# A gated feed-forward layer on eight cores: down weights as plain float32 products instead of split pairs

## The chip, the cores and the metric

The kernel runs on all 8 cores of one Trainium2 chip, as one launch. Each core computes 128 of the 1024 rows of the result, so every weight matrix is read by every core, and no core waits for another. The metric is the device time in microseconds of the slowest core. Engines are named as in the profile: PE is TensorE, PEld its weight load, DVE is VectorE, ACT is ScalarE, POOL is GpSimd, SP is the engine that issues most of the transfers.

## The reference, cut to what matters

Eight layers follow one another, each adding to `x`: attention and clustered linear, latent attention and ranked linear, rotary attention and gated feed-forward, linear attention and quantised feed-forward. The change is in the sixth, the gated feed-forward layer (`_L2_ffn_ref`), whose input is the layer norm of `x`:

```python
def _L2_ffn_ref(x, W_gate, W_up, W_down):      # D_MODEL = 512, D_FF = 1376
    xf = x.reshape(-1, x.shape[-1])
    up = jnp.einsum('td,fd->tf', xf, W_up)
    gate = jax.nn.silu(jnp.einsum('td,fd->tf', xf, W_gate))
    h = gate * up
    y = jnp.einsum('tf,df->td', h, W_down)
    return y.reshape(out_shape)
...
x = x + _L2_ffn_ref(_layernorm(x, axis=-1), L2_ffn_W_gate, L2_ffn_W_up, L2_ffn_W_down)
x = x + _L3_xattn_ref(_layernorm(x, axis=-1), ctx_4096, ctx_4096)
x = x + _L3_ffn_ref(_layernorm(x, axis=-1), L3_ffn_gate_w, ...)
```

Everything is float32. `y` is a product over 1376 hidden features, which the kernel takes in 11 blocks: ten of 128 and one of 96.

## The kernel before

**Tiling.** A core holds its 128 rows of `x` (`m.x_own`, 128 x 512) in SBUF throughout. The 1376 hidden features are worked in three chunks `c` of 512, 512 and 352 columns, which hold 4, 4 and 3 of the 11 blocks.

**Steps and their order.** `gated_feedforward` writes one list of steps, `schedule`, and each engine walks the same list and does its own part of each step:

```python
schedule = [("gate", 0), ("up", 0), ("gate", 1), ("up", 1), ("turn", 0), ("gate", 2), ("up", 2), ("turn", 1), ("down", 0), ("down", 1), ("turn", 2), ("down", 2)]
```

In `gate` and `up` PE multiplies the turned rows by the weights into a PSUM bank; ACT takes the silu of the gate (L1418) and DVE multiplies it by `up` into `hid` (L1437). In `turn` PE transposes the chunk's blocks of `hid` into PSUM (L1478), and they are copied to SBUF. In `down` PE multiplies the turned blocks by the down weights and sums all 11 blocks in one bank, `y_ps`. At the end DVE adds `y_ps` to `m.x_own` (L1447) and normalises the rows (`normalise`, L112 on), which releases the next layer. In `down` DVE also does one piece of the quantised layer's preparation, `scale_zeros` (L1754), after the products of the chunks 0 and 2 have been put in its list.

**Split pairs.** Before, all weights of this layer are multiplied as two rounded parts of the type float32r. `Stream` has 8 buffers (`RAW`) into which SP loads pieces of 128 x 1024 floats, and 4 buffers (`SPLIT`) each for the high and the low part. For a piece ACT copies the raw weights to the rounded high part (`Stream.high`, L222). The low part, raw minus high, is made by two engines (`Stream.low`, L230): DVE the first 0.625 of the columns, POOL the rest. These "split" steps run three pieces ahead of the products (`AHEAD`) and are woven into `schedule` by `with_splits`. A raw buffer is loaded again once both low halves of its former piece are made. The turned hidden rows are split too: ACT makes the high part `hTh` (L1423), DVE the low part `hTl` (L1441). A product is then three PE instructions, high by high, high by low, low by high (`split_product`, L253 to L255). `down` waits for `hTl` and for both low halves of its piece.

**What other layers do.** The attention layers multiply loaded pieces without a split (`Stream.plain`, for example L1149 and L1262): the float32 operands go to `pe.matmul` as they are, one call for each block of 128. The output product of a group of heads (L1262) is such a loop: four calls, one for each of the four heads (`HG = 4`).

**After this layer** come linear attention (L1590, L1597) and the quantised feed-forward: 14 tiles `t`, each with a product for the zero points (L1827), 24 products of gate and up (L1841) and, three tiles later, 12 of down (L1855).

Of the kernel before, what the change touches and what calls it, by code (L numbers as in the profile page):

```python
# [15 lines left out]
F32 = mybir.dt.float32  # L16
F32R = mybir.dt.float32r
# [149 lines left out]
class Stream:  # L167
# [72 lines left out]
    def with_splits(self, schedule, pieces, before=0):  # L240
# [5 lines left out]
            splits = [("split", k + AHEAD) for k in ks]  # L246
            out += splits[:before] + [(step, i)] + splits[before:]
        return out


def split_product(pe, ps, x, w, start, stop):

    pe.matmul(ps, x[0], w[0], start=start, stop=False)  # L253
    pe.matmul(ps, x[0], w[1], start=False, stop=False)
    return pe.matmul(ps, x[1], w[0], start=False, stop=stop)  # L255


class Memory:
# [1097 lines left out]
def gated_feedforward(m, beside):  # L1356
# [4 lines left out]
    PER = 512 // P  # L1361
    sil = [m.sb(f"f2_silu_{u}", [P, 512]) for u in range(2)]
    hid = m.sb("f2_hidden", [P, FF])
    hTh, hTl = (m.sb(f"f2_hiddenT_{h}", [P, len(blocks), P], F32R) for h in ("high", "low"))
    g_ps, u_ps, hT_ps, y_ps = m.ps[1:3], m.ps[3:5], m.ps[5:7], m.ps[7]
    S = lambda h: m.sem(f"f2_{h}")
    s_g, s_u, s_sil, s_hid, s_ht, s_hT, s_y = (S(h) for h in ("gate", "up", "silu", "hidden", "hidden_turned", "hiddenT_high", "y"))
    s_hTl, s_scales = S("hiddenT_low"), S("row_scales")


    pairs = lambda c: [blocks[b:min(b + 2, c * PER + PER)] for b in range(c * PER, min(len(blocks), (c + 1) * PER), 2)]
# [6 lines left out]
    def stream():  # L1378
        for step, c in schedule:
            names = pieces(step, c)  # L1380
            for h, name in enumerate(names):
                ends = {"gate": s_g, "up": s_u, "down": s_y}[step]
                used = (ends, c + 1) if h + 1 == len(names) else next_half(m)
                if step == "down":
                    pair = pairs(c)[h]
                    b = c * PER + 2 * h
                    if pair[-1][1] == P:
                        m.stream.add(name, P, len(pair) * D, m.d["f2_down"][:, b * D:(b + len(pair)) * D], used, by_vector=0.625)
                    else:
                        assert len(pair) == 1  # L1390
                        m.stream.add(name, pair[0][1], D, m.d["f2_down_rest"], used, by_vector=0.625)
                else:
                    at, width = chunks[c]
                    first = KT * at + h * KT // 2 * width
                    m.stream.add(name, P, KT // 2 * width, m.d[f"f2_{step}"][:, first:first + KT // 2 * width], used, by_vector=0.625)
        ph.schedule = m.stream.with_splits(schedule, pieces, before=1)
    ph.stream = stream

    def turned_blocks(c, dst):
# [10 lines left out]
    def scalar(act):  # L1410
        def gate(c):
            w = chunks[c][1]
            act.wait_ge(s_g, c + 1)
            if c >= 2:
                act.wait_ge(s_hid, c - 1)
            if c == 0:
                act.wait_ge(s_scales, 1)
            act.activation(sil[c % 2][:, 0:w], g_ps[c % 2][:, 0:w], ACT.Silu, scale=m.rstd[:, 0:1]).then_inc(s_sil, 1)  # L1418

        def turn(c):  # L1420
            act.wait_ge(s_ht, c + 1)
            for dst, src in turned_blocks(c, hTh):
                last = act.activation(dst, src, ACT.Copy)  # L1423
            last.then_inc(s_hT, 1)
        run(ph.schedule, dict(gate=gate, turn=turn, split=lambda k: m.stream.high(act, k)))
    ph.scalar = scalar

    def vector(ve, order):
# [4 lines left out]
        def up(c):  # L1433
# [1 line left out]
            ve.wait_ge(s_sil, c + 1)  # L1435
            ve.wait_ge(s_u, c + 1)
            ve.scalar_tensor_tensor(hid[:, at:at + w], u_ps[c % 2][:, 0:w], m.rstd[:, 0:1], sil[c % 2][:, 0:w], ALU.mult, ALU.mult).then_inc(s_hid, 1)  # L1437
        def turn(c):
            ve.wait_ge(s_hT, c + 1)
            for (low, src), (high, _) in zip(turned_blocks(c, hTl), turned_blocks(c, hTh)):  # L1440
                last = ve.tensor_tensor(low, src, high.bitcast(F32), ALU.subtract)  # L1441
            last.then_inc(s_hTl, 1)
        def down(c):
            beside.beside(ve, c)
        run(ph.schedule, dict(up=up, turn=turn, down=down, split=lambda k: m.stream.low(ve, "vector", k)))
        ve.wait_ge(s_y, len(chunks))
        order.link(ve.tensor_tensor(m.x_own[:, :], m.x_own[:, :], y_ps[:, :], ALU.add))  # L1447
        normalise(m, ve, order, m.xn[:, :], m.x_own[:, :]).then_inc(m.s_xn, 1)
# [6 lines left out]
    def tensor(pe):  # L1455
# [17 lines left out]
        def turn(c):  # L1473
            pe.wait_ge(s_hid, c + 1)
            if c >= 2:
                pe.wait_ge(s_hTl, c - 1)
            for at, (i, rows) in enumerate(blocks[c * PER:(c + 1) * PER]):
                last = pe.transpose(hT_ps[c % 2][0:rows, at * P:(at + 1) * P], hid[:, i:i + rows], m.ident[:, :])  # L1478
            last.then_inc(s_ht, 1)

        def down(c):
            pe.wait_ge(s_hTl, c + 1)
            for h, pair in enumerate(pairs(c)):
                hi, lo = m.stream.parts(pe, f"f2_down{c}_{h}")
                for at, (_, rows) in enumerate(pair):
                    b = c * PER + 2 * h + at
                    cols = slice(at * D, (at + 1) * D)
                    last = split_product(pe, y_ps[:, :], (hTh[0:rows, b, :], hTl[0:rows, b, :]), (hi[0:rows, cols], lo[0:rows, cols]),
                                         b == 0, b == len(blocks) - 1)
                last.then_inc(*((s_y, 1) if h + 1 == len(pairs(c)) else (m.s_half, 1)))  # L1490
        run(ph.schedule, dict(gate=gate, up=up, turn=turn, down=down))
    ph.tensor = tensor
# [556 lines left out]
```

## Time and profile before

| | |
|---|---|
| median of 3 runs | 405.02 us (403.76 to 405.45) |
| the profiled execution, own time | 405.89 us |
| its span on the slowest core (5) | 404.1 us |
| spans of the 8 cores | 396.1 to 404.1 us |
| PE busy | 346.1 us (86%), 1749 instructions |
| DVE busy | 218.8 us (54%) |
| ACT busy | 136.5 us (34%) |
| POOL busy | 101.0 us (25%) |
| gated layer on core 5, from its first product to DVE's add | 292.37 to 326.04 us |

The profile is of one execution. Its numbers are of the slowest core unless another is named; the eight cores run the same program on their own clocks, and their spans differ by up to 8 us. "Busy" is time in which an engine holds an instruction; since matmuls overlap, the distance from start to start says what one costs in a row of them. The granted clock is the share of TensorE's 2.4 GHz that the throttle let through: 1.00 or 0.50, and a mean between them where a stretch has both.

### The profile page before, as it was taken

What the parts mean: (1) busy time and instruction counts of PE and PEld (TensorE: products, weight loads), DVE (VectorE), ACT (ScalarE), POOL (GpSimd) and SP (SyncE); (2) the same over time, 40 slices, a digit from 0 to 9 for tenths busy, and PEclk for the clock granted to TensorE, in tenths of its full rate; (3) what the DMA queues carried; (4) which work ended last, traced back from release to release, by engine and by line L of the source; (5) the groups of instructions that cost most, each with busy time, mean ns of one, the idle gap of its engine ahead of it and who ended that gap; (6) DMA issues with size and microseconds to landing.
All of it is one profiled execution on the core that took longest, in us unless ns stands there. A gap on an engine that the chain in (4) does not pass through costs nothing.

```text
span 404.1 us, 5313 instructions; the slowest of 8 cores (396.1 to 404.1 us)
## 1 busy us (share of the span) xinstructions
PE 346.1 (86%) x1749; PEld 227.9 (56%) x1749; DVE 218.8 (54%) x653; ACT 136.5 (34%) x382; POOL 101.0 (25%) x136
## 2 busy tenths in 40 slices
PE   0699999779999998758899999998699754999995
PEld 0598665655556655334455555564377532777773
DVE  5747843445664445155443344351767955338885
ACT  3444204423434322201121111122366502537771
POOL 2231001212110000000321111110347900257772
PEclk9999989999999999969999999999979965559999
DMA  7999937799999866425659776766448000000000
GB/s 208 231 303 143 209 132 214 270 240 217 284 291 256 288 217 224 121 86 156 210 163 234 265 253 204 212 213 206 158 146 274 0 0 0 2 2 3 2 2 26
DMA packets 21610, 67.35 MB, mean 167 GB/s; under 512 B 3002, under 2 KB 3898, under 8 KB 21576
## 3 DMA queue, kind: packets, MB, share of 16 engines
q1 hardware_dynamic: 18864, 60.59, 47.7%
q0 software_dynamic: 1904, 5.51, 9.1%
q10 hardware_dynamic: 808, 0.84, 0.8%
q8 instruction: 16, 0.26, 0.3%
q14 instruction: 18, 0.15, 0.1%
HBM read 72.17 MB, written 0.26 MB: 179 GB/s over the span
## 4 chain that ended last, share of the span: by engine, by line
PE 76%; DVE 11%; ACT 4%; POOL 4%; issue 3%; DMA 1%; POOLq 0%; DVEq 0%; ACTq 0%
PE bank L1262 14%; PE bank L1149 13%; PE bank L1841 6%; PE bank L1176 6%; PE bank L1251 4%; PE bank L1221 4%; POOL sb_weights_low L230 3%; PE bank L1827 3%; PE bank L901 3%; PE bank L707 2%; PE bank L1855 2%; PE bank L1189 2%; PE bank L1235 2%; PE bank L695 1%; PE bank L55 1%
## 5 line engine op out<-in xcount | busy, mean ns | idle before, releaser
L1149 PE MATMUL bank<-sb_weights,sb_x_normed_turned 128*128 128x512 f32 x128 | 60.2, 598 | 2.6 <-ACT sb_x_normed_turned L313 1.4
L1262 PE MATMUL bank<-sb_weights,sb_heads 128*128 128x512 f32 x128 | 57.7, 594 | 0.8 <-DVE sb_heads L1136 0.8
L930 POOL TENSOR_TENSOR sb_probs<-sb_probs,sb_a_rtotal 128x256 f32<-128x256 f32 (+1 forms) x16 | 10.8, 676 | 133.6 <-DVE sb_a_rtotal L1127 133.6
L1262 PEld LDWEIGHTS bank<-sb_weights,sb_heads 128*128 128x128 f32 x128 | 23.1, 190 | 24.1 <-issue 23.0
L1149 PEld LDWEIGHTS bank<-sb_weights,sb_x_normed_turned 128*128 128x128 f32 x128 | 22.3, 190 | 20.8 <-issue 17.2
L1001 ACT ACTIVATE sb_qT<-bank 128x512 f32<-128x512 f32 x16 | 9.6, 597 | 71.6 <-PE bank L1189 71.6
L230 POOL TENSOR_TENSOR sb_weights_low<-sb_weights,sb_weights_high 128x384 fp32r<-128x384 f32 (+2 forms) x18 | 27.1, 1531 | 16.7 <-ACT sb_weights_high L222 16.7
L1136 DVE COPY sb_heads<-bank 128x512 f32<-128x512 f32 x16 | 11.1, 691 | 35.0 <-PE bank L1251 35.0
L1775 DVE SCALAR_TENSOR_TENSOR sb_f_gate_up<-bank,sb_f_scales,sb_f_gate_up 128x128 f32<-128x128 f32 x56 | 19.4, 346 | 18.9 <-PE bank L1841 11.1
L1841 PE MATMUL bank<-sb_f_x_part,sb_f_w 128*128 128x128 bf16 x336 | 26.8, 250 | 0.0
L1841 PEld LDWEIGHTS bank<-sb_f_x_part,sb_f_w 128*128 128x128 bf16 x336 | 24.6, 115 | 2.6 <-issue 1.9
L230 DVE TENSOR_TENSOR sb_weights_low<-sb_weights,sb_weights_high 128x640 fp32r<-128x640 f32 (+2 forms) x18 | 18.4, 1041 | 5.5 <-ACT sb_weights_high L222 5.0
L951 POOL TENSOR_TENSOR sb_q_rows<-sb_a_q_cos,sb_a_q_sin 128x512 f32<-128x512 f32 x8 | 10.1, 1268 | 39.4 <-DVE sb_a_q_sin L1074 39.4
L1024 ACT ACTIVATE sb_probs<-bank,sb_a_nbias 128x128 f32<-128x128 f32 x32 | 11.3, 366 | 21.0 <-DVE sb_a_nbias L1125 21.0
L1798 DVE SCALAR_TENSOR_TENSOR sb_probs<-bank,sb_f_down_scales,sb_probs 128x128 f32<-128x128 f32 x52 | 16.8, 342 | 1.0 <-PE bank L1855 0.9
L222 ACT ACTIVATE sb_weights_high<-sb_weights 128x1024 fp32r<-128x1024 f32 (+2 forms) x18 | 16.5, 968 | 0.8 <-PE bank L255 0.8
L901 PE MATMUL bank<-sb_weights,sb_ctx_turned_own 128*128 128x256 f32 x64 | 16.6, 413 | 0.0
L685 PE MATMUL bank<-sb_weights_high 128*128 128x512 f32 x12 | 6.9, 576 | 10.7 <-POOL sb_weights_low L474 10.7
L1124 DVE TENSOR_REDUCE sb_a_max<-bank 128x4 f32<-128x512 f32 x8 | 5.5, 692 | 18.7 <-PE bank L1221 18.7
L1119 DVE TENSOR_TENSOR sb_probs<-sb_probs,sb_a_mask 128x256 f32<-128x256 f32 x8 | 3.4, 426 | 22.0 <-ACT sb_probs L1018 22.0
L1176 PE MATMUL bank<-sb_weights,sb_ctx_turned_own 128*128 128x256 f32 x64 | 15.2, 380 | 0.0
L1176 PE MATMUL bank<-sb_weights,sb_a_x_turned_swapped 128*128 128x256 f32 x64 | 15.1, 379 | 0.0
(272 smaller groups left out, 691.6 us busy)
## 6 DMA issues: line engine op xcount, KB each, us to landing
sb_weights<-in_a_w SPq DMA_DIRECT2D x88, 512.0 KB, 5.4
sb_f_w<-in_f_w POOLq DMA_DIRECT2D x7, 768.0 KB, 12.7
sb_weights<-in_f_down SPq DMA_DIRECT2D x5, 512.0 KB, 5.3
sb_weights<-in_f_gate SPq DMA_DIRECT2D x4, 512.0 KB, 4.7
sb_weights<-in_f_up SPq DMA_DIRECT2D x4, 512.0 KB, 4.8
sb_weights<-in_c_w SPq DMA_DIRECT2D x2, 512.0 KB, 9.5
sb_weights<-in_r_w SPq DMA_DIRECT2D x2, 512.0 KB, 5.4
sb_l_x_twice<-in_x SPq DMA_DIRECT2D x3, 256.0 KB, 4.9
```

What stands on the lines that cost most here:

```text
L222: act.activation(self.hi[k % SPLIT][piece.rows, piece.cols], self.raw[n % RAW][piece.rows, piece.cols], ACT.Copy).then_inc(self.s_high, 1)
L230: eng.tensor_tensor(self.lo[k % SPLIT][r, c], self.raw[n % RAW][r, c], self.hi[k % SPLIT][r, c].bitcast(F32), ALU.subtract).then_inc(self. ...
L901: last = pe.matmul(pair_ps[pair][:, at:at + KV], m.ctxT_own[:, k, :], w[:, k * KV:(k + 1) * KV], start=(k == 0), stop=(k == KT - 1))
L1149: last = pe.matmul(q_ps[g][:, :], m.xT[:, k, :], w[:, i * D:(i + 1) * D], start=(k == 0), stop=(k == KT - 1))
L1176: last = pe.matmul(kv_ps[:, 0:KV], rows, w[:, k * KV:(k + 1) * KV], start=(k == 0), stop=(k == KT - 1))
L1221: last = pe.matmul(s_ps[:, at * KEYS:(at + 1) * KEYS], qT[:, b, 2 * hp:2 * hp + 2, :].rearrange("p h r -> p (h r)"), kT[:, 0, b * C:(b + 1 ...
L1251: last = pe.matmul(o_ps[:, b * 256:(b + 1) * 256], lhs, rhs, start=True, stop=True)
L1262: last = pe.matmul(y_ps[:, :], o[:, h, :, :].rearrange("p b r -> p (b r)"), w[:, c], start=(g == 0 and h == 0), stop=(g == G - 1 and h == ...
L1775: gate = ve.scalar_tensor_tensor(a, g_ps[u][:, g * P:(g + 1) * P], sgu[:, 0, t, g:g + 1], a, ALU.mult, ALU.add)
L1798: ins = ve.scalar_tensor_tensor(a, ps, scale, a, ALU.mult, ALU.add)
L1827: pe.matmul(corr_ps[:, 0:2 * P], sz[:, t * P:(t + 1) * P], xs[:, :, :].rearrange("p j t -> p (j t)"), start=True, stop=True).then_inc(s_co ...
L1841: last = pe.matmul(ps[u][:, g * P:(g + 1) * P], w[:, t, c:c + P], xp[i][:, g, :], start=(i == 0), stop=(i == PARTS - 1))
```

## The change

The three steps `turn`, `down` and the split steps of the down weights change; `gate` and `up` stay as they are.

- The six pieces of down weights are added to the stream with `split=False`: no high part on ACT, no low halves on DVE and POOL. `with_splits` gets no pieces for `down`.
- The turned hidden rows are copied once, as float32, by ACT. DVE's `turn` step is gone.
- `down` waits for the copied rows and for the loaded piece, and multiplies each block in one `pe.matmul` of float32 by float32, in place of three of float32r. The raw buffers of down pieces hold the layer's last pieces, so that no load waits for them.

```diff
-    hTh, hTl = (m.sb(f"f2_hiddenT_{h}", [P, len(blocks), P], F32R) for h in ("high", "low"))
+    hT = m.sb("f2_hiddenT", [P, len(blocks), P])
...
-                        m.stream.add(name, P, len(pair) * D, m.d["f2_down"][:, b * D:(b + len(pair)) * D], used, by_vector=0.625)
+                        m.stream.add(name, P, len(pair) * D, m.d["f2_down"][:, b * D:(b + len(pair)) * D], used, split=False)
...
-        ph.schedule = m.stream.with_splits(schedule, pieces, before=1)
+        ph.schedule = m.stream.with_splits(schedule, lambda step, c: [] if step == "down" else pieces(step, c), before=1)
...
-        def turn(c):
-            ve.wait_ge(s_hT, c + 1)
-            for (low, src), (high, _) in zip(turned_blocks(c, hTl), turned_blocks(c, hTh)):
-                last = ve.tensor_tensor(low, src, high.bitcast(F32), ALU.subtract)
-            last.then_inc(s_hTl, 1)
...
         def down(c):
-            pe.wait_ge(s_hTl, c + 1)
+            pe.wait_ge(s_hT, c + 1)
             for h, pair in enumerate(pairs(c)):
-                hi, lo = m.stream.parts(pe, f"f2_down{c}_{h}")
+                w = m.stream.plain(pe, f"f2_down{c}_{h}")
                 for at, (_, rows) in enumerate(pair):
...
-                    last = split_product(pe, y_ps[:, :], (hTh[0:rows, b, :], hTl[0:rows, b, :]), (hi[0:rows, cols], lo[0:rows, cols]),
-                                         b == 0, b == len(blocks) - 1)
+                    last = pe.matmul(y_ps[:, :], hT[0:rows, b, :], w[0:rows, cols], start=(b == 0), stop=(b == len(blocks) - 1))
```

In the program of before, PE has this around the start of `down` (names are output and inputs; `x4` is four alike in a row; the first row is `turn` of chunk 1, the last one shown belongs to the third block):

```order
556 L1478 MATMUL bank<-sb_ident,sb_f_hidden 128x128 x4
557 L253 MATMUL bank<-sb_weights_high,sb_f_hiddenT_high 128x512
558 L254 MATMUL bank<-sb_weights_low,sb_f_hiddenT_high 128x512
559 L255 MATMUL bank<-sb_weights_high,sb_f_hiddenT_low 128x512
560 L253 MATMUL bank<-sb_weights_high,sb_f_hiddenT_high 128x512
561 L254 MATMUL bank<-sb_weights_low,sb_f_hiddenT_high 128x512
562 L255 MATMUL bank<-sb_weights_high,sb_f_hiddenT_low 128x512
563 L253 MATMUL bank<-sb_weights_high,sb_f_hiddenT_high 128x512
```

In the changed program PE has this from the same `turn` to the end of the layer (line numbers are 12 or 13 lower there, since lines above went away):

```order
556 L1466 MATMUL bank<-sb_ident,sb_f_hidden 128x128 x4
557 L1476 MATMUL bank<-sb_weights,sb_f_hiddenT 128x512 x8
558 L1466 MATMUL bank<-sb_ident,sb_f_hidden 128x128 x2
559 L1466 MATMUL bank<-sb_ident,sb_f_hidden 96x128
560 L1476 MATMUL bank<-sb_weights,sb_f_hiddenT 128x512 x3
```

Eleven instructions stand where 33 stood, in the same order against the transposes, and they read the raw buffers.

DVE before, from the `hid` of chunk 1 to the final add:

```order
880 L1437 SCALAR_TENSOR_TENSOR sb_f_hidden<-bank,sb_ln_rstd,sb_f_silu 128x512
881 L230 TENSOR_TENSOR sb_weights_low<-sb_weights,sb_weights_high 128x440
882 L1441 TENSOR_TENSOR sb_f_hiddenT_low<-bank,sb_f_hiddenT_high 128x512
883 L230 TENSOR_TENSOR sb_weights_low<-sb_weights,sb_weights_high 128x440
884 L230 TENSOR_TENSOR sb_weights_low<-sb_weights,sb_weights_high 128x640 x2
885 L1437 SCALAR_TENSOR_TENSOR sb_f_hidden<-bank,sb_ln_rstd,sb_f_silu 128x352
...
889 L1754 SCALAR_TENSOR_TENSOR sb_f_scale_zero<-sb_f_zero,sb_f_scale_zero 4x1792
...
894 L1754 SCALAR_TENSOR_TENSOR sb_f_scale_zero<-sb_f_zero,sb_f_scale_zero 4x1792
895 L1447 TENSOR_TENSOR sb_x_own<-sb_x_own,bank 128x512
```

and in the changed program:

```order
880 L1430 SCALAR_TENSOR_TENSOR sb_f_hidden<-bank,sb_ln_rstd,sb_f_silu 128x512
881 L230 TENSOR_TENSOR sb_weights_low<-sb_weights,sb_weights_high 128x440 x2
882 L1430 SCALAR_TENSOR_TENSOR sb_f_hidden<-bank,sb_ln_rstd,sb_f_silu 128x352
883 L1741 SCALAR_TENSOR_TENSOR sb_f_scale_zero<-sb_f_zero,sb_f_scale_zero 4x1792 x2
884 L1435 TENSOR_TENSOR sb_x_own<-sb_x_own,bank 128x512
```

Ten instructions of DVE are gone (six low halves, four of L1441), and both `scale_zeros` stand directly ahead of the final add.

## Rows read from the trace of the kernel before

**Rows 1.** The view of the cores: span and mean granted clock.
```profile
core 2: 399.0 us, clock 0.944
core 5: 404.1 us, clock 0.932
core 7: 400.7 us, clock 0.936
```

**Rows 2.** The chain that ended last, core 5: start us, length us, what.
```profile
311.71 10.21 POOL sb_weights_low L230 x5
326.04 0.70 DVE sb_x_own L1447
```

**Rows 3.** PE's timeline, core 5: start, length, line, operands, idle before.
```profile
307.56 0.60 PE L1478 MATMUL bank<-sb_ident,sb_f_hidden 128*128 128x128 f32 x4
307.92 0.41 PE L55 MATMUL bank<-sb_weights_high,sb_x_turned_high 128*128 128x352 f32 x1
...
311.91 0.60 PE L1478 MATMUL bank<-sb_ident,sb_f_hidden 128*128 128x128 f32 x4
313.49 0.47 PE L253 MATMUL bank<-sb_weights_high,sb_f_hiddenT_high 128*128 128x512 f32 x1 [0.98 <-POOL sb_weights_low L230]
...
319.65 0.49 PE L1478 MATMUL bank<-sb_ident,sb_f_hidden 128*128 128x128 f32 x3
322.05 0.47 PE L253 MATMUL bank<-sb_weights_high,sb_f_hiddenT_high 128*128 128x512 f32 x1 [1.91 <-POOL sb_weights_low L230]
```

**Rows 4.** Timelines of POOL, ACT and DVE, core 5, same columns.
```profile
311.71 12.53 POOL L230 TENSOR_TENSOR sb_weights_low<-sb_weights,sb_weights_high 128x384 fp32r<-128x384 f32 x6 [1.40 <-ACT sb_weights_high L222]
...
320.18 0.54 ACT L1423 ACTIVATE sb_f_hiddenT_high<-bank 128x256 fp32r<-128x256 f32 x2 [2.75 <-PE bank L1478]
...
317.08 2.83 DVE L1754 SCALAR_TENSOR_TENSOR sb_f_scale_zero<-sb_f_zero,sb_f_scale_zero 4x1792 f32<-4x1792 int32 x1
```

**Rows 5.** Attention layer: the chain that ended last, and PE's timeline.
```profile
160.48 3.44 PE bank L1262 x8
...
167.58 3.70 PE L1262 MATMUL bank<-sb_weights,sb_heads 128*128 128x512 f32 x8 [0.78 <-DVE sb_heads L1136]
...
171.32 0.70 DVE sb_x_own L1140
```

**Rows 6.** Granted clock (PEclk, third from the end) in stretches of core 5.
```profile
300.00:311.90 11.90, 11.54 (x57) 9.11 (x56) 9.76 (x12) 8.14 (x12) 9.86 (x9) 1.00 0.74 231
...
322.00:326.00 4.00, 3.95 (x9) 2.35 (x9) 1.79 (x1) 0.03 (x1) 2.24 (x1) 0.57 0.00 0
```

**Rows 7.** Transfers of the down weights, core 5: SP's timeline, and times to landing.
```profile
308.43 0.33 SPq L206 DMA_DIRECT2D sb_weights<-in_f_down_rest  x1
...
DMA to landing us min/median/max: 3.2/5.3/6.0
```

**Rows 8.** First product of the quantised layer, timelines of cores 5, 2 and 7.
```profile
343.55 1.22 PE L1827 MATMUL bank<-sb_f_x_sums,sb_f_scale_zero 36*128 36x256 f32 x2 [0.65 <-ACT sb_f_x_sums L1713]
...
343.28 1.22 PE L1827 MATMUL bank<-sb_f_x_sums,sb_f_scale_zero 36*128 36x256 f32 x2 [0.65 <-ACT sb_f_x_sums L1713]
...
340.71 1.22 PE L1827 MATMUL bank<-sb_f_x_sums,sb_f_scale_zero 36*128 36x256 f32 x2 [0.65 <-ACT sb_f_x_sums L1713]
```

**Rows 9.** Stretches in which the clock rose in that layer: cores 5, 2, 7.
```profile
362.00:364.00 2.00, 2.00 (x24) 1.90 (x22) 0.69 (x3) 0.00 (x0) 0.72 (x2) 0.64 0.00 0
...
350.00:352.00 2.00, 2.00 (x15) 1.37 (x13) 1.55 (x5) 1.22 (x5) 0.22 (x1) 0.61 0.00 0
...
356.00:358.00 2.00, 2.00 (x17) 1.26 (x17) 0.54 (x2) 1.89 (x8) 0.74 (x2) 0.79 0.03 8
```

**Rows 10.** Core 2: PE's turn of chunk 1, and DVE's final add.
```profile
312.31 0.60 PE L1478 MATMUL bank<-sb_ident,sb_f_hidden 128*128 128x128 f32 x4
...
325.76 0.69 DVE L1447 TENSOR_TENSOR sb_x_own<-sb_x_own,bank 128x512 f32<-128x512 f32 x1 [1.57 <-PE bank L255]
```

More of the change, by code:

```diff
@@ L248, in with_splits @@
         return out
[L251 to L255, printed above, removed]
 class Memory:
@@ L1367, in gated_feedforward @@
     s_g, s_u, s_sil, s_hid, s_ht, s_hT, s_y = (S(h) for h in ("gate", "up", "silu", "hidden", "hidden_turned", "hiddenT_high", "y"))
-    s_hTl, s_scales = S("hiddenT_low"), S("row_scales")
+    s_scales = S("row_scales")
     pairs = lambda c: [blocks[b:min(b + 2, c * PER + PER)] for b in range(c * PER, min(len(blocks), (c + 1) * PER), 2)]
@@ L1387, in stream @@
                     if pair[-1][1] == P:
-                        m.stream.add(name, P, len(pair) * D, m.d["f2_down"][:, b * D:(b + len(pair)) * D], used, by_vector=0.625)
+                        m.stream.add(name, P, len(pair) * D, m.d["f2_down"][:, b * D:(b + len(pair)) * D], used, split=False)
                     else:
                         assert len(pair) == 1
-                        m.stream.add(name, pair[0][1], D, m.d["f2_down_rest"], used, by_vector=0.625)
+                        m.stream.add(name, pair[0][1], D, m.d["f2_down_rest"], used, split=False)
                 else:
@@ L1421, in turn @@
             act.wait_ge(s_ht, c + 1)
-            for dst, src in turned_blocks(c, hTh):
+            for dst, src in turned_blocks(c, hT):
                 last = act.activation(dst, src, ACT.Copy)
@@ L1437, in up @@
             ve.scalar_tensor_tensor(hid[:, at:at + w], u_ps[c % 2][:, 0:w], m.rstd[:, 0:1], sil[c % 2][:, 0:w], ALU.mult, ALU.mult).then_inc(s_hid, 1)
-        def turn(c):
-            ve.wait_ge(s_hT, c + 1)
-            for (low, src), (high, _) in zip(turned_blocks(c, hTl), turned_blocks(c, hTh)):
-                last = ve.tensor_tensor(low, src, high.bitcast(F32), ALU.subtract)
-            last.then_inc(s_hTl, 1)
         def down(c):
             beside.beside(ve, c)
-        run(ph.schedule, dict(up=up, turn=turn, down=down, split=lambda k: m.stream.low(ve, "vector", k)))
+        run(ph.schedule, dict(up=up, down=down, split=lambda k: m.stream.low(ve, "vector", k)))
         ve.wait_ge(s_y, len(chunks))
@@ L1475, in turn @@
             if c >= 2:
-                pe.wait_ge(s_hTl, c - 1)
+                pe.wait_ge(s_hT, c - 1)
             for at, (i, rows) in enumerate(blocks[c * PER:(c + 1) * PER]):
```

## The prediction

> **What bounds the kernel now.** The view of the cores comes first [rows 1]: the time is that of core 5, whose span is 404.1 us; cores 2 and 7 end at 399.0 and 400.7. The device time of the profiled execution, 405.89, is 1.8 more than that span, and the median of the runs, 405.02, lies 0.9 below it. I work out the change on core 5 and take it off the median.
>
> The chain of waits comes next, in the stretch of the gated layer [rows 2]. From 311.71 on it is not PE but POOL: five low halves of weights in a row. DVE's final add starts at 326.04. PE's timeline shows how POOL gets there [rows 3]. The transposes of chunk 1 start at 311.91. PE then waits for POOL until 313.49. The 24 products of chunks 0 and 1 run from there to 319.65. The transposes of chunk 2 take 0.49 us, and after 1.91 us of idle, again for POOL, the last nine products start at 322.05. POOL's six low halves of down weights take 12.53 us end to end [rows 4]. So this stretch is bound by POOL with PE close behind. It makes 14.13 us from 311.91 to 326.04, and the change touches nothing ahead of it: gate and up keep their split, and ACT's first high part of a down piece comes after the last one of up.
>
> **The change, part by part.**
>
> *The products.* 33 float32r products go, 11 float32 products come. What one costs has to be read with care. The attention layer has the same form, 128 x 512 float32 from raw pieces. There the chain shows "L1262 x8" in 3.44 us [rows 5], 0.43 us a record. But the program has four calls there, one for each head. So a float32 product is two records, 0.86 us at the full clock. Its float32r counterparts: 24 products in 6.16 us [rows 3], 0.257 each with their small gaps, 0.77 for the three of a block. One block costs PE 0.09 us more than before; the change makes PE's own work longer, not shorter, and lives by what PE no longer waits for.
>
> *The start.* After the transposes of chunk 0 the next product began 0.36 us after their start (307.56 to 307.92) [rows 3]. Down can follow the transposes of chunk 1 in the same way, at 311.91 + 0.36 = 312.27. Its other inputs are there. The last piece of down weights was asked for at 308.43 and the longest landing took 6.0 us [rows 7], so it lands by 314.4; it is the last one used, and the ones before it were asked for earlier. No load moves: a down piece takes the buffer of a gate or up piece, whose low halves are made as before. The copy of chunk 1's turned rows is needed only after half of the 16 records; ACT, free of the high parts of down weights, makes it in some 0.6 us right after the transposes.
>
> *Chunks 0 and 1.* Eight products, 16 records at 0.43: 6.88 us, to 319.15. Before, they ended (the next transposes started) at 319.65.
>
> *Turning chunk 2.* Transposes 0.49, then ACT's two copies 0.54 [rows 3, 4] with about 0.1 for the two hand-overs: 319.15 + 1.12 = 320.27. Before this took 2.40 us, with DVE's low part and POOL's low half behind ACT. `hid` of chunk 2 has long been ready.
>
> *Chunk 2.* Three products, six records. After a wait, eight such records took from 167.58 to the start of DVE's add at 171.32, 3.74 us [rows 5]; less two at 0.43 that is 2.88. So DVE's add starts at 320.27 + 2.88 = 323.15. Before, these products took 3.99 us to the add, since the granted clock fell: its mean is 0.57 from 322 to 326, where it is 1.00 before [rows 6]. PE had been idle for 1.91 us just ahead of that fall. In the change the idle is about 0.6 us, so I let the clock stay up.
>
> *The sum on core 5:* 326.04 - 323.15 = 2.89 us. By terms: start 1.22 earlier, chunks 0 and 1 0.72 longer, the turn 1.28 shorter, chunk 2 1.11 shorter. On core 2, where the clock did not fall, the stretch was 325.76 - 312.31 = 13.45 us [rows 10] and becomes 11.24: 2.21 us.
>
> *What else goes.* POOL's 12.53 us, ACT's copies and DVE's low halves go from engines that then wait; they are worth the waits counted above and nothing besides. DVE's two `scale_zeros` now come in a row after `hid` of chunk 2, near 312.7. The longest seen took 2.83 us [rows 4], so they end by 318.4, 4.8 us ahead of the add: nothing. Without that cover they would cost up to 5.7 us.
>
> *A rule against the change.* The trace has a float32 product of two records as 0.86/0.257 = 3.3 times a float32r one with its gaps. The Trainium skill, "FP8 and Floating Point Precision", section "TensorE Precision Notes", says that true float32 takes four passes through the array. An estimate by that page's four passes at 0.257 us each would be 1.03 us a product, 1.9 us more over the 11, and a time near 403.5. The row of the same form decides here.
>
> *What lies behind.* Linear attention and the start of the quantised layer hang on DVE's add in one chain, so they move with it. The quantised layer starts at the low clock, and it matters when the clock rises. From the mean clocks [rows 9] the rise came at 363.4 on core 5 (0.64 of two us), 351.6 on core 2 and 356.8 on core 7: 19.9, 8.3 and 16.1 us after the first product of the layer [rows 8]. From that product to the end of the span it took 60.5 us on core 5, 55.7 on core 2, 59.9 on core 7 [rows 1, 8]. So the late rise is why core 5 is the slowest: 4.8 us for 11.6 us at the low clock, 0.41 a us. A start that moves by 2.9 us will have the rise at another place relative to it. Its cost is bounded by 0 (as late as now) and -4.8 (as early as on core 2). The slowest of eight cores is likely one with a late rise still, so I take the smallest step seen, core 7's: -0.6.
>
> The total is 405.02 - 2.9 - 0.6 = 401.5 us.
>
> **The rivals.**
>
> *The clock falls in the turn of chunk 2, as now.* For it: it did on the slowest core. Against it: the idle ahead shrinks from 1.91 to some 0.6 us. Price: six records at half the clock, 6 x 0.43 = 2.6 us; with an unmoved rise later on, 405.02 - 2.9 + 2.6 = 404.7, no change.
>
> *The gain is given back in the quantised layer.* Another core becomes slowest: core 2's 399.0 - 2.2 with core 5's late rise (+4.8) is 401.6, 2.5 below core 5 now, 402.5 by the median. For no gain at all the rise would have to come 2.9/0.41 = 7 us later than the latest seen. I give 404 to this rival.
>
> *Slower: down runs at the low clock.* One mechanism, at the first product of down: if the clock falls there, every record costs 0.43 more, which eats the 2.9 us from the seventh record on; with all 22 it is 9.5, and the time 405.0 - 2.9 + 9.5 = 411.6. Against it: the clock is 1.00 from 300 to 311.9 with PE busy 11.54 of 11.90 us [rows 6], and down now follows without a pause.
>
> *Faster: the rise comes early on all cores.* As on core 2: 405.0 - 2.9 - 4.8 = 397.3.
>
> *A float32 product is one record.* Then the change does more than I count: 11 x 0.43 = 4.7 less, 396.8. Against it: eight records for four calls [rows 5].
>
> **How the numbers follow.** My forecast, a gain between 2.1 (the late rise as now, or core 2 slowest) and 4.5 (2.9 and a rise some 4 us earlier), has 0.79. Early rise on all cores 0.04, one record 0.02: faster 0.85. Clock falls in the turn 0.06, gain given back 0.05: no change within 0.5% (2.0 us, about what a measurement of this kernel can tell) 0.11. Slower 0.04. The range 399.4 to 403.4 takes in the bounds of the rise, the shorter gain of core 2 and half a us of spread of the median; the four-pass estimate sits at its upper end.
>
> **What would show it.** In the profile of the changed kernel: 22 records of the down product, about 0.43 us from start to start, the first within 0.4 us of the transposes' start; no idle but one of about 0.6 us between transposes and chunk 2; 11.2 us from the transposes of chunk 1 to the final add on every core (14.1 before); both `scale_zeros` over before 318.5; POOL idle after its last low half of up. Records 0.25 us apart, or 11 of them, would make the price wrong; a mean clock under 1.00 between 312 and 323 would bring in the first or third rival; a right stretch with a wrong total would point to the rise in the quantised layer, to be read against its first product on each core.

## The result and the profile after

| | before | changed |
|---|---|---|
| median, 7 runs each | 404.82 us (403.76 to 406.67) | 402.13 us (401.07 to 421.85) |
| ratio, 95% interval | | 0.9909 (0.9883 to 0.9934) |
| profiled execution | 405.89 us | 402.41 us |
| spans of the 8 cores | 396.1 to 404.1 us | 393.8 to 400.6 us |
| turn of chunk 1 to DVE's final add | 14.1 us on 4 cores, 13.45 on 4 | 11.31 us on all 8 |
| POOL busy, slowest core | 101.0 us | 89.0 us |

The change saves 0.9%, 3.7 us by the ratio (2.7 to 4.7 by its interval) and 2.7 by the medians; 401.5 was forecast. Ratios, here and below, leave out executions in which one half of the chip ran slower than the other or the total lay more than 1.5% above the kernel's fastest; medians do not, which is why the two do not always agree.

The cores of the changed kernel:

```profile
core 1: 396.9 us, clock 0.961
...
core 5: 399.7 us, clock 0.940
core 6: 400.6 us, clock 0.932
```

The chain that ended last, slowest core (6), in the stretch of [rows 2] (start us, length us, what):

```profile
312.02 0.44 PE bank L1466 x4
312.46 6.87 PE bank L1476 x16
319.33 0.34 PE bank L1466 x3
319.69 0.56 ACT sb_f_hiddenT L1416 x2
320.29 2.86 PE bank L1476 x6
323.17 0.70 DVE sb_x_own L1435
```

POOL, which filled this stretch in [rows 2], is not in it. What is left is PE's own work and one hand-over to ACT. PE's timeline answers to [rows 3]; L1466 is the transposes, L1476 the down products:

```profile
307.48 0.60 PE L1466 MATMUL bank<-sb_ident,sb_f_hidden 128*128 128x128 f32 x4
...
311.86 0.60 PE L1466 MATMUL bank<-sb_ident,sb_f_hidden 128*128 128x128 f32 x4
312.30 7.03 PE L1476 MATMUL bank<-sb_weights,sb_f_hiddenT 128*128 128x512 f32 x16
319.16 0.49 PE L1466 MATMUL bank<-sb_ident,sb_f_hidden 128*128 128x128 f32 x3
320.29 2.84 PE L1476 MATMUL bank<-sb_weights,sb_f_hiddenT 128*128 128x512 f32 x6 [0.64 <-ACT sb_f_hiddenT L1416]
```

The 0.98 us of waiting for POOL ahead of chunk 0 are gone, and 1.91 us have become 0.64, with ACT as the releaser. The program's 8 and 3 products show as 16 and 6 records. DVE and POOL, to be held against [rows 4]:

```profile
312.63 4.05 DVE L1741 SCALAR_TENSOR_TENSOR sb_f_scale_zero<-sb_f_zero,sb_f_scale_zero 4x1792 f32<-4x1792 int32 x2
323.17 0.69 DVE L1435 TENSOR_TENSOR sb_x_own<-sb_x_own,bank 128x512 f32<-128x512 f32 x1 [6.49 <-PE bank L1476]
...
309.47 1.19 POOL L230 TENSOR_TENSOR sb_weights_low<-sb_weights,sb_weights_high 128x264 fp32r<-128x264 f32 x1 [0.47 <-ACT sb_weights_high L222]
```

Both `scale_zeros` end at 316.7, then DVE waits 6.49 us for PE. POOL has nothing after 310.7. The granted clock (third from the end), over the stretch, and where it rose in the quantised layer on cores 6, 5 and 1, beside [rows 6, 9]:

```profile
311.86:323.17 11.31, 10.64 (x31) 4.72 (x28) 4.52 (x3) 2.43 (x4) 0.00 (x0) 1.00 0.03 9
352.00:354.00 2.00, 2.00 (x19) 1.26 (x17) 0.65 (x3) 1.74 (x8) 0.52 (x1) 0.72 0.00 0
...
358.00:360.00 2.00, 2.00 (x21) 1.82 (x18) 1.30 (x6) 0.26 (x1) 0.11 (x1) 0.67 0.00 0
...
345.00:347.00 2.00, 2.00 (x18) 1.38 (x17) 0.72 (x3) 1.42 (x5) 0.22 (x1) 0.73 0.00 0
```

The clock no longer falls inside down. By these means it rose at 353.1, 359.3 and 346.1, and with the first product of that layer at 340.69, 338.94 and 341.63 that is 12.4, 20.4 and 4.5 us after it. From that product to the end it took 59.9, 60.8 and 55.3 us. So the eight cores still differ by the clock of the last layer, as before. Between the two profiled executions the slowest core went from 404.1 to 400.6 us: it began the stretch 0.05 us earlier, the stretch is 2.82 shorter, the way from DVE's add to the last layer's first product took 17.5 both times, and the last layer is 0.6 shorter.

### The profile page after: what moved, and what is told of

It reads as the page before. It is cut to its first block, busy times and chain, and to the rows that moved or that the text cites. A ratio compares the mean times of both kernels' runs of the same rounds, so it can differ in the third digit from the quotient of the medians.

```text
span 400.6 us, 5260 instructions; the slowest of 8 cores (393.8 to 400.6 us)
## 1 busy us (share of the span) xinstructions
PE 344.8 (86%) x1738; PEld 224.2 (56%) x1738; DVE 210.9 (53%) x643; ACT 131.5 (33%) x376; POOL 89.0 (22%) x130
## 4 chain that ended last, share of the span: by engine, by line
PE 79%; DVE 11%; ACT 4%; issue 3%; POOL 1%; DMA 1%; DVEq 0%; ACTq 0%
PE bank L1255 14%; PE bank L1142 13%; PE bank L1828 6%; PE bank L1169 6%; PE bank L1244 4%; PE bank L1214 4%; PE bank L1814 3%; PE bank L894 3%; PE bank L1842 3%; PE bank L700 2%; PE bank L1476 2%; PE bank L1182 2%; PE bank L1228 2%; PE bank L55 2%; PE bank L688 1%
## 5 line engine op out<-in xcount | busy, mean ns | idle before, releaser
L923 POOL TENSOR_TENSOR sb_probs<-sb_probs,sb_a_rtotal 128x256 f32<-128x256 f32 (+1 forms) x16 | 10.8, 677 | 133.6 <-DVE sb_a_rtotal L1120 133.6
L1762 DVE SCALAR_TENSOR_TENSOR sb_f_gate_up<-bank,sb_f_scales,sb_f_gate_up 128x128 f32<-128x128 f32 x56 | 19.4, 347 | 15.5 <-ACT sb_f_gate_up L1707 8.0
L1828 PE MATMUL bank<-sb_f_x_part,sb_f_w 128*128 128x128 bf16 x336 | 24.8, 239 | 0.0
L1828 PEld LDWEIGHTS bank<-sb_f_x_part,sb_f_w 128*128 128x128 bf16 x336 | 22.6, 108 | 2.5 <-issue 1.9
L230 POOL TENSOR_TENSOR sb_weights_low<-sb_weights,sb_weights_high 128x384 fp32r<-128x384 f32 (+1 forms) x12 | 15.0, 1276 | 15.3 <-ACT sb_weights_high L222 15.3
L678 PE MATMUL bank<-sb_weights_high 128*128 128x512 f32 x12 | 6.9, 576 | 10.8 <-POOL sb_weights_low L467 10.8
L230 DVE TENSOR_TENSOR sb_weights_low<-sb_weights,sb_weights_high 128x640 fp32r<-128x640 f32 (+1 forms) x12 | 12.7, 1080 | 4.5 <-ACT sb_weights_high L222 4.1
L1169 PEld LDWEIGHTS bank<-sb_weights,sb_a_x_turned_swapped 128*128 128x128 f32 x64 | 12.1, 190 | 4.6 <-issue 3.3
```

The lines of the kernel that those rows point to most:

```text
L230: eng.tensor_tensor(self.lo[k % SPLIT][r, c], self.raw[n % RAW][r, c], self.hi[k % SPLIT][r, c].bitcast(F32), ALU.subtract).then_inc(self. ...
L1169: last = pe.matmul(kv_ps[:, 0:KV], rows, w[:, k * KV:(k + 1) * KV], start=(k == 0), stop=(k == KT - 1))
L1762: gate = ve.scalar_tensor_tensor(a, g_ps[u][:, g * P:(g + 1) * P], sgu[:, 0, t, g:g + 1], a, ALU.mult, ALU.add)
L1828: last = pe.matmul(ps[u][:, g * P:(g + 1) * P], w[:, t, c:c + P], xp[i][:, g, :], start=(i == 0), stop=(i == PARTS - 1))
```

## The experiments

The stretch is always that from the start of the transposes of chunk 1 to DVE's final add; it is given for cores whose granted clock was 1.00 in it. Each ratio is to executions of the kernel before that were made beside it; their median was 406.34 us for e1 to e4 and 405.6 to 406.0 for the others, where the result's was 404.82.

### e1: the old products without low halves

```diff
-                        m.stream.add(name, ..., used, by_vector=0.625)
+                        m.stream.add(name, ..., used, by_vector=0.625, low=False)
...
-            pe.wait_ge(s_hTl, c + 1)
+            pe.wait_ge(s_hT, c + 1)
...
+                pe.wait_ge(m.stream.s_high, k + 1)
+                hi = lo = m.stream.hi[k % SPLIT]
...
-                    last = split_product(pe, y_ps[:, :], (hTh[0:rows, b, :], hTl[0:rows, b, :]), ...
+                    last = split_product(pe, y_ps[:, :], (hTh[0:rows, b, :], hTh[0:rows, b, :]), ...
```

> Before, with the low parts of the down weights and of the turned hidden rows left out: the three products of a block are all high by high, so the result lacks the low parts. The 33 float32r products of before stay, the low halves of POOL and DVE go. It asks what the waits for low halves were worth with the old products. Theory (the wait for POOL and DVE was the bound, and a float32 product costs PE a little more than three of float32r): the stretch from the transposes of chunk 1 to DVE's final add takes 14.1 us in the kernel before and 11.3 in the changed one; here 0.36 + 24 x 0.25 + 1.1 + 2.4 = 9.9 us, so about 1.4 shorter than in the changed kernel. Rival (PE's products alone set the stretch, and the gain came from cheaper products): 13 us or more, near the kernel before.

Core 0, PE's timeline and DVE's add:

```profile
313.15 0.60 PE L1473 MATMUL bank<-sb_ident,sb_f_hidden 128*128 128x128 f32 x4
...
319.16 0.49 PE L1473 MATMUL bank<-sb_ident,sb_f_hidden 128*128 128x128 f32 x3
320.28 0.50 PE L253 MATMUL bank<-sb_weights_high,sb_f_hiddenT_high 128*128 128x512 f32 x1 [0.64 <-ACT sb_f_hiddenT_high L1423]
...
322.70 0.69 DVE L1442 TENSOR_TENSOR sb_x_own<-sb_x_own,bank 128x512 f32<-128x512 f32 x1 [4.73 <-PE bank L255]
```

The stretch is 9.55 us, 0.35 less than expected: 3.9 less than the 13.45 of before, with the same 33 products, and 1.76 less than in the changed kernel. So the waits for low parts were worth 3.9 us, and the change pays 1.76 of it back in dearer products. The rival's 13 us is out.

The total does not show this gain. It was 404.78 us in the one execution made, 1.6 under the kernel before beside it. The slowest core was 1, which reached the stretch late:

```profile
316.08 0.60 PE L1473 MATMUL bank<-sb_ident,sb_f_hidden 128*128 128x128 f32 x4
```

On the eight cores of the changed kernel that start lay between 308.3 and 314.9. Core 1 had two long stretches at a granted clock of 0.81 behind it (the last section has them).

### e2: the new products with the old preparation

```diff
-                hi, lo = m.stream.parts(pe, f"f2_down{c}_{h}")
+                m.stream.parts(pe, f"f2_down{c}_{h}")
+                raw = m.stream.plain(pe, f"f2_down{c}_{h}")
...
-                    last = split_product(...)
+                    last = pe.matmul(y_ps[:, :], hTh[0:rows, b, :].bitcast(F32), raw[0:rows, cols], ...)
```

> The changed products with the old preparation: one float32 product a block from the raw piece, but high parts, low halves and the split of the turned rows are still made and waited for as before (the rows multiplied are the rounded high part alone, so the result lacks their low part). Theory (the gain is the wait that went): down starts 1.2 us late again and chunk 2 waits for POOL's last low half; the stretch is 13.6 to 14.2 us (before 14.1, changed 11.3) and the total within 1 us of the kernel before, 404 to 405.5. Rival (the gain came with the form of the products): the stretch 11.3 us and the total near 402.

Core 0:

```profile
315.06 0.60 PE L1478 MATMUL bank<-sb_ident,sb_f_hidden 128*128 128x128 f32 x4
316.76 7.10 PE L1489 MATMUL bank<-sb_weights,sb_f_hiddenT_high 128*128 128x512 f32 x16 [1.10 <-POOL sb_weights_low L230]
323.70 0.49 PE L1478 MATMUL bank<-sb_ident,sb_f_hidden 128*128 128x128 f32 x3
325.48 2.84 PE L1489 MATMUL bank<-sb_weights,sb_f_hiddenT_high 128*128 128x512 f32 x6 [1.29 <-DVE sb_f_hiddenT_low L1441]
```

The stretch is 13.3 us (five cores), where 13.6 to 14.2 was expected, and the kernel is as slow as before or a little slower: 408.19 us against 406.34, ratio 1.0036 (1.0003 to 1.0068). That is 1.5 us more by the ratio, where 1 us at most was expected, and the median lies 2.7 above the expected 405.5. Cores 2 and 3 took 15.5 us for the stretch, at a granted clock of 0.82. The new products alone bring nothing. The wait ahead of chunk 0 is back, and that ahead of chunk 2 is DVE's low part of the turned rows, 1.29 us; POOL's half of that piece had ended 0.4 us before, at 325.0.

### e3: every down product twice

```diff
+                    pe.matmul(y_ps[:, :], hT[0:rows, b, :], w[0:rows, cols], start=(b == 0), stop=False)
-                    last = pe.matmul(..., start=(b == 0), stop=(b == len(blocks) - 1))
+                    last = pe.matmul(..., start=False, stop=(b == len(blocks) - 1))
```

> The changed kernel with every down product made twice into the same sum (the layer's down term counts double). It prices a float32 product by itself. Theory (two records, 0.86 us): 44 records, the stretch 11.3 + 11 x 0.86 = 20.8 us. Rival one (one record, 0.43): 16.0 us. Rival two (four passes at the float32r distance of 0.257): 22.6 us. The total moves by the stretch, and by 0 to 5 us either way by where the clock rises in the quantised layer.

Core 1, the first two products of down and the next one:

```profile
320.26 1.02 PE L1476 MATMUL bank<-sb_weights,sb_f_hiddenT 128*128 128x512 f32 x2
321.12 1.02 PE L1477 MATMUL bank<-sb_weights,sb_f_hiddenT 128*128 128x512 f32 x2
321.98 1.02 PE L1476 MATMUL bank<-sb_weights,sb_f_hiddenT 128*128 128x512 f32 x2
```

Each call is two records, and calls start 0.86 us apart. The stretch is 20.75 us; less 11.31, by eleven, a product costs 0.858 us. One record and 22.6 us are out. The total was 415.09 us in one execution, where 9.4 us of stretch on the 402 of the changed kernel would be 411.5. Core 1 was the slowest, with a span of 413.3 us. It began the stretch at 319.83, 8.0 us later than core 6 of the changed kernel, and its last layer took 55.3 us where core 6's took 59.9. With the 9.4 of the stretch that makes 12.8, against 12.7 between the spans. Its clock rose early; what made it the slowest was the late start, and it too had stretches at 0.81 behind it.

### e4: chunk 1 alone split

```diff
+    SPLIT_DOWN = (1,)
...
+                if c in SPLIT_DOWN:
+                    hi, lo = m.stream.parts(pe, f"f2_down{c}_{h}")
+                else:
+                    w = m.stream.plain(pe, f"f2_down{c}_{h}")
```

> The changed kernel with chunk 1 alone split as before: POOL and DVE are idle then, and its low halves are due only after the products of chunk 0. Theory (a block of three float32r products is 0.1 to 0.15 us cheaper where nothing waits for its parts): the stretch 11.3 - 4 x 0.13 = 10.8 us, the total 0.5 us less than the changed kernel, which only the profile can show. Rival (the low halves are late here too): a wait of 0.5 us or more ahead of chunk 1, and a stretch of 11.3 us or more.

Core 0:

```profile
309.97 0.60 PE L1482 MATMUL bank<-sb_ident,sb_f_hidden 128*128 128x128 f32 x4
310.40 3.60 PE L1499 MATMUL bank<-sb_weights,sb_f_hiddenT 128*128 128x512 f32 x8
...
314.07 0.39 PE L254 MATMUL bank<-sb_weights_low,sb_f_hiddenT_high 128*128 128x512 f32 x1
314.30 0.40 PE L255 MATMUL bank<-sb_weights_high,sb_f_hiddenT_low 128*128 128x512 f32 x1
...
316.64 0.49 PE L1482 MATMUL bank<-sb_ident,sb_f_hidden 128*128 128x128 f32 x3
```

No wait shows ahead of chunk 1. Turn to turn takes 6.67 us, 0.63 less than the changed kernel's 7.30; the stretch is 10.66 (10.8 expected). A float32r product here starts 0.233 us after the one before, 0.70 for a block against 0.86. The total does not show it: 0.9922 (0.9866 to 0.9977), beside 0.9909 of the changed kernel.

### e5 and e6: PE kept at work ahead of the quantised layer

```diff
         run(ph.schedule, dict(gate=gate, up=up, turn=turn, down=down))
+        for _ in range(5):
+            pe.matmul(m.ps[6][:, :], hT[:, 0, :], hT[:, 0:4, :].rearrange("p b t -> p (b t)"), start=True, stop=True)
...
         last.then_inc(s_y, 1)
+        for _ in range(4):        # e6 alone
+            pe.matmul(m.ps[6][:, :], m.fill[:, 0, :], m.fill[:, 0:4, :].rearrange("p b t -> p (b t)"), start=True, stop=True)
         turn_tokens(m, pe, 7, 0)
```

> The changed kernel with five more float32 products (ten records, 4.3 us at the full clock) behind the last down product, into a bank that nobody reads, in the 4.9 us in which PE is idle while DVE normalises. It asks whether the low clock of the quantised layer comes from the idle stretches ahead of it. Theory (the clock falls because PE idles after down and between the steps of linear attention): the first of three idle stretches is covered, so the clock falls one stretch later, during or after the transposes of linear attention, and the quantised layer still starts at 0.50; the total within 1 us of the changed kernel. Rival (the fall right after down decides): the clock is 1.00 at the first product of the quantised layer and the total 5 to 8 us less.

> The changed kernel with PE kept at work in both long idle stretches ahead of the quantised layer: five more float32 products behind down and four ahead of the transposes for layer 7, into a bank that nobody reads. Theory (the late rise costs 0.41 us for each us at the low clock, and idle PE causes it): the clock stays at 1.00 up to the first product of the quantised layer or falls there for a short time only; against rises 6 to 23 us after that product in the changed kernel the slowest core gains 5 to 8 us, the total is 395 to 398 us, and the spans of the cores lie closer together. Rival (the clock of the quantised layer follows from its own products, whatever stood ahead): it falls and rises as before and the total stays at 402, or is longer by what the extra products delay.

Stretches of time with the granted clock third from the end: the changed kernel's core 6 (behind down, and in the quantised layer), then e5's core 0, then e6's core 2:

```profile
323.00:332.00 9.00, 3.77 (x13) 2.52 (x12) 6.05 (x21) 0.63 (x1) 0.00 (x0) 0.66 0.00 0
341.00:352.00 11.00, 11.00 (x78) 8.62 (x77) 3.95 (x12) 5.21 (x15) 3.66 (x7) 0.50 0.01 1
```

```profile
323.00:332.00 9.00, 6.66 (x23) 3.14 (x21) 6.74 (x23) 0.63 (x1) 0.00 (x0) 1.00 0.00 0
340.00:345.00 5.00, 5.00 (x31) 3.51 (x32) 1.40 (x4) 1.64 (x6) 0.06 (x1) 0.50 0.00 0
```

```profile
323.00:332.00 9.00, 7.52 (x26) 3.70 (x25) 6.95 (x24) 0.63 (x1) 0.00 (x0) 1.00 0.00 0
343.00:385.00 42.00, 38.71 (x496) 29.86 (x496) 33.53 (x115) 29.36 (x106) 32.34 (x68) 1.00 0.01 2
```

In e5 the clock stays up behind down and the quantised layer still starts at 0.50; the total is 401.6 us, ratio 0.9892 (0.9828 to 0.9956), the changed kernel's. In e6 it stays up on every core until that layer's first product begins; on cores 0 and 5 it falls within 0.5 us of that start and is back after some 3 us (the changed kernel's rises came 3.9 to 20.6 us after the product). From there to the end it takes 53.4 to 54.9 us on all eight cores, against 55.2 to 60.9 in the changed kernel; from the add to that product it takes 15.8 instead of 17.5. The median is 397.85 us, the ratio 0.979 (0.9751 to 0.9828), whose interval lies below the changed kernel's. The total is within the expected 395 to 398. So the low clock of that layer comes with the idle stretches ahead, not with the layer's own products, and filling them takes most of it away. That it does so always is not shown: e11, below, has a core on which the same filling did not help.

### e7, e8, e11, e12: the change with the clock held up in both

`keep_busy` is the same filler, from operands that both kernels have:

```diff
+def keep_busy(m, pe, products):
+    for _ in range(products):
+        pe.matmul(m.ps[6][:, :], m.ident[:, :], m.ctxT_own[:, :, :].rearrange("p k t -> p (k t)"), start=True, stop=True)
```

> The kernel before with extra float32 products that nobody reads: five behind the last down product and four ahead of the transposes for the quantised layer, as in e6 (here from the identity and the turned context). With the clock of the quantised layer held up in both, this run against the next one gives what the change itself is worth. Theory (the change is worth its stretch, 13.45 or 14.1 us less 11.3): this kernel takes 2.1 to 2.8 us more than e8. Rival (a part of the measured gain of the change came from an earlier rise of the clock): the distance is the same 2.1 to 2.8 us, but the distance of the two kernels without extra products, 2.7 to 3.7, is larger than it. Rival two (the change is worth 3.5 us or more by itself): 3.5 us or more.

> The changed kernel with the same nine extra products as e7. Theory: as e6, 396 to 398.5 us, every core within 3 us at equal start, the layer behind down 1.7 us shorter than without them, since linear attention runs at the full clock too.

> e7 once more beside e12, since e7 gave no interval: the kernel before with the nine extra products that keep PE busy ahead of the quantised layer. Theory (the change is worth its shorter stretch, 2.1 us on cores whose clock stays up in it and 2.8 where it falls): this kernel is 2.1 to 2.8 us slower than e12. Rival (the clock after the stretch adds to the gain): 3.5 us or more. On cores whose granted clock is 1.00 from the transposes of chunk 1 to the first quantised product, that way takes 29.3 us here and 27.1 in e12.

> The changed kernel with the same nine products: 396 to 398.5 us, 2.1 to 2.8 less than e11 by the theory, 3.5 or more by the rival.

| | kernel | median | ratio to before |
|---|---|---|---|
| e7 | before, filled | 417.99 us | none |
| e8 | changed, filled | 397.94 us | 0.9792 (0.9723 to 0.9860) |
| e11 | before, filled | 404.01 us | 0.9832 (0.9809 to 0.9856) |
| e12 | changed, filled | 398.02 us | 0.9826 (0.9807 to 0.9845) |

e7 gave no interval, and its median of 417.99 us is not used. In e8 the way from DVE's add to the first quantised product took 15.8 us on six cores and 16.4 on two, 1.7 and 1.1 less than in the changed kernel.

By the ratios e11 and e12 are 0.2 us apart, and each interval reaches 1.0 us or less to either side. The expected 2.1 to 2.8 is not there: on the slowest core, by which the kernel is timed, the theory failed. The four executions behind e11's ratio took 397.9 to 398.9 us, the five of e12 397.4 to 398.3. Averaged over the eight cores these executions are 1.5 us apart. The medians are 6.0 apart because e11's other five executions took 404.0 to 423.1.

Core by core the profiles do agree with the theory. On core 5 the granted clock was 1.00 from the turn of chunk 1 to the first product of the quantised layer, in e11 (first two rows, an execution of 404.01 us) and in e12:

```profile
308.68 0.60 PE L1485 MATMUL bank<-sb_ident,sb_f_hidden 128*128 128x128 f32 x4
337.93 0.70 PE L1835 MATMUL bank<-sb_f_x_sums,sb_f_scale_zero 36*128 36x256 f32 x2 [1.26 <-ACT sb_f_x_sums L1721]
...
310.30 0.60 PE L1473 MATMUL bank<-sb_ident,sb_f_hidden 128*128 128x128 f32 x4
337.42 0.70 PE L1822 MATMUL bank<-sb_f_x_sums,sb_f_scale_zero 36*128 36x256 f32 x2 [1.26 <-ACT sb_f_x_sums L1708]
```

That is 29.25 us in e11 and 27.12 in e12, 2.13 apart, which is 13.44 less 11.31. But the slowest core is another one each time, and what it adds is the clock's doing. On e11's slowest, core 1, the clock fell at the start of the quantised layer in spite of the extra products and came back only 20 us later. From 342 to 361 us PE was busy for 19.00 us, at 0.50 (third from the end):

```profile
342.00:361.00 19.00, 19.00 (x133) 14.63 (x132) 6.21 (x19) 9.26 (x31) 8.46 (x17) 0.50 0.00 1
```

It took 60.8 us from there to the end, against 53.5 on core 5. The stretch's gain is shown. How much of it reaches the total stays open: with the extra products in both kernels none can be told from zero on the slowest core, and in the two kernels without them a part of the 3.7 us may be the clock's.

### e9 and e10: the other two falls

```diff
 def turn_tokens(m, pe, layer, bank):
+    keep_busy(m, pe, {3: 4, 5: 2, 7: 4}.get(layer, 0))
     pe.wait_ge(m.s_xn, normed(layer))
```

> As e8, with four extra products more in the 4.3 us of idle ahead of the ranked layer and two in the 2.4 us ahead of the gated layer, where the clock falls too (175.6 to 182.5 and 291.7 to 298.5 on core 6 of the changed kernel). Theory (idle PE ahead of a layer costs about half of the low stretch that follows): both falls are gone or short, 2.5 us less for the first and 1.5 to 2.5 less for the second, where POOL's low halves are close behind; the total 4 to 5 us under e8, 392 to 394. Rival (the low halves bound the gated layer whatever the clock): the second gives nothing, the total 394.5 to 396.

> e9 with chunk 1 of down split as in e4. Theory: the 0.65 us that e4 took off the stretch stay, the total 0.65 under e9. Rival: float32r products at the full clock on all cores meet the 0.81 clock that e1 and e4 showed on some, and it is no faster than e9.

Granted clock from 171 to 182 and from 287 to 298 us in the changed kernel (core 6):

```profile
171.00:182.00 11.00, 6.03 (x17) 3.83 (x17) 6.37 (x31) 0.99 (x3) 0.00 (x0) 0.71 0.28 92
287.00:298.00 11.00, 7.88 (x22) 5.26 (x21) 7.82 (x21) 3.02 (x4) 1.01 (x2) 0.71 0.62 197
```

and in e9 (core 0), with a row of PE's timeline of its slowest core, 3:

```profile
171.00:182.00 11.00, 8.94 (x33) 4.67 (x31) 5.92 (x29) 1.26 (x4) 0.00 (x0) 1.00 0.31 99
287.00:298.00 11.00, 8.17 (x35) 5.98 (x34) 7.53 (x17) 7.30 (x8) 4.64 (x4) 1.00 0.57 186
...
297.10 0.48 PE L55 MATMUL bank<-sb_weights_high,sb_x_turned_high 128*128 128x512 f32 x1 [2.16 <-POOL sb_weights_low L230]
```

Both falls are gone on that core, and six of eight spans are under 391 us. The total is 396.73 us, ratio 0.9736 (0.9656 to 0.9816), the lowest here; its profiled execution took 395.45. Of the 4 to 5 us expected under e8 the medians show 1.2 and the ratios 2.3, and the intervals overlap. The last row tells one reason: at the full clock PE comes to the gated layer's first pieces sooner and waits 2.16 us for POOL's low halves of gate and up (2.14 to 2.16 on all cores), 0.36 on core 5 of the kernel before. On two cores, 4 and 3, the clock then fell after that wait, at 297.4 and 298.5. That is the rival's point, in part. These two are also the slowest cores, and they lost more in the last layer: 57.6 us from its first product to the end, where cores 0, 1 and 5 took 53.5. e10 gave 398.38 us, 0.9805 (0.9733 to 0.9878), no less than e9. Its stretch is 10.66 to 10.74 us, as in e4, and no total shows it. Its rival's reason, the 0.81 clock, did not occur.

## Why the prediction was right, and where it was off

The measured median, 402.13, lies within 399.4 to 403.4, 0.6 above the forecast. The steps inside the stretch are shown one by one below; the step behind it, and with it the closeness of the total, owes something to luck.

- **POOL as the bound, its wait as the gain.** Shown by e1 and e2: without low parts the stretch falls from 13.45 to 9.55 with the old products, and with them it stays at 13.3 under the new ones.
- **The price of a product.** 0.86 us forecast from the attention layer, 0.858 measured (e3). This was the term on which the sum hung: a product counted as one record would have promised 4.7 us more. Against float32r the forecast used 0.257 with gaps; back to back it is 0.233 (e4), so a block costs 0.16 us more on PE, not 0.09, as e1 confirms with 1.76/11. The Trainium skill, "FP8 and Floating Point Precision", "TensorE Precision Notes", has true float32 as four passes. An estimate by that page's four passes at 0.233 us would be 0.93 us a product. The trace has 0.858, which is 3.7 times 0.233, so the measurement decides against four full passes of that price. The prediction's estimate of 1.03 was too dear for two reasons: it took the distance with gaps for a pass, and the four passes themselves are a little too many.
- **The stretch.** Forecast 11.24 us, measured 11.31 on all eight cores. Start 312.30 - 311.86 = 0.44 (0.36 forecast), 16 records 6.86 (6.88), turn of chunk 2 1.13 (1.12), chunk 2 to the add 2.88 (2.88). The step "the clock stays up" held on every core, so the rival in which it falls in the turn did not come. More runs bear it out. With 1.91 us of idle ahead of chunk 2 the clock fell there on 11 of 24 cores (4 of before, 2 of e7, 5 of e11). With 0.64 us it fell on none of 48 (the changed kernel, e5, e6, e8, e9, e12).
- **What hides.** `scale_zeros`, the loads and ACT's copies cost nothing, as forecast.
- **"11.2 us on every core (14.1 before)".** Wrong for the kernel before: the 14.1 us were four cores'; the other four had 13.45, as the prediction's own core 2 did. The gain is 2.8 or 2.1 us, by core.
- **The last layer's clock, -0.6 us.** The least certain term, and right by luck. The step took over the behaviour of one core of before. In the profile after, the slowest core did take 59.9 us from the first product, as assumed, but with a rise after 12.4 us and a second fall near the end, at 390.7, where core 7 of before had 16.1 and its own late fall. The bound "as late as now" failed: two cores rose 20.4 and 20.6 us after the product, later than the 19.9 of before, three as early as 4 us. e5 and e6 show that this spread goes with the idle stretches ahead. And e11 and e12, 0.2 us apart, show that a shorter stretch need not shorten the total by as much as it did here.

## What to carry to other kernels

Splitting float32 into rounded pairs makes PE cheaper (0.70 against 0.86 us a block) and three other engines dearer (ACT's high parts, the low halves of DVE and POOL). Where one of those engines is the chain, as POOL was here at 12.5 us for six pieces, the plain product wins although PE works longer. Before pricing a product, compare the calls in the program with the records in the trace. And where PE idles for a few us between layers, look at the granted clock of what follows: work that nobody reads, put into the idle, was worth more here (4 us) than the change itself (2.7 us), both by the medians. The two gains do not simply add: with that work in both kernels, the change brought 0.2 us.

## What the runs showed of the hardware that was not expected

In e1 to e4 the granted clock was 0.81, neither of its two levels, in stretches of several us, on some cores and not on others, around down and elsewhere. Core 2 of e2 and PE's timeline there, then core 1 of e3 in an attention layer:

```profile
311.00:325.00 14.00, 11.72 (x24) 5.11 (x25) 11.00 (x11) 5.86 (x8) 9.78 (x6) 0.81 0.01 4
...
311.99 8.66 PE L1489 MATMUL bank<-sb_weights,sb_f_hiddenT_high 128*128 128x512 f32 x16 [1.06 <-POOL sb_weights_low L230]
...
104.00:118.00 14.00, 13.73 (x47) 8.49 (x48) 7.50 (x28) 5.00 (x17) 1.34 (x3) 0.81 1.02 280
```

Sixteen records take 8.66 us instead of 7.10, and the stretch 15.5 instead of 13.3. In e4 it was all of cores 4 to 7 at some time between 313 and 318.5. Core 1 of e3 had four such stretches of some 14.5 us between 67.5 and 170.5, core 1 of e1 two of 15 us, and both reached down late. All four runs were made on one chip; e5 to e12 were made on three others, and none of their traces, nor those of the two kernels of the result, shows 0.81 for as long as 1 us on any core. The Trainium skill, "TensorE: Matmul & The Clock Gate", Part 1, tells of a peak-current limiter that takes a whole die to 13/16 of the clock when three of its cores run dense products. 13/16 is 0.8125, and e4's four cores agree with it; in e2 only two cores of each die showed it around down. Core 1 of e12, on another chip, had 1.00 from 104 to 118 us, where core 1 of e3 had 0.81. None of the runs was made to test its cause.

The quantised layer at the low clock has PE busy without a pause (11.00 of 11 us on core 6), and yet the clock stayed at 0.50 for up to 20 us; on core 2 of e6 it stayed at 1.00 through the same products. So a busy PE does not by itself go with the full clock here. What ran ahead of the layer goes with it in e5 and e6, but does not tell all: core 1 of e11 had the same extra products ahead, and 19.00 busy us of 19 at 0.50.
